# A four-layer gated cross-attention network on one core: loads moved between queues, constants' semaphore divided, a mask and a scale folded, step orders replaced

### Which function is being tuned?

```
x = x + tanh(g_xattn[i]) * xattn_i(norm(x), ctx, ctx)     # i = 0..3
x = x + tanh(g_ffn[i])   * ffn_i(norm(x))

xattn_0: q, k, v = x Wq + bq, ctx Wk + bk, ctx Wv + bv, with NaN -> 0 and values clamped to +-10000
         16 heads of width 8; scores = q k / sqrt(8) + attn_bias; masked to -10000; softmax; out Wo + bo
ffn_0:   8 experts, each takes its 16 best tokens of a sequence
xattn_1: 16 heads of width 64, causal softmax
ffn_1:   x and a 128 x 128 weight rounded to 8-bit integers, then multiplied
xattn_2: 16 heads of width 8, squared ReLU in place of softmax, masked
ffn_2:   31 routed experts (top 3) and a shared one
xattn_3: as xattn_0, without bias and mask
ffn_3:   gate, up and down weights and activations rounded to 4-bit floats in blocks of 16
```

### Which lines change?

All loads that GpSimd issued now stand on SyncE's queue, ahead of the second turn's x and of the second mask, and x is the first load of all. The constants and the first layer's biases stand on ScalarE's queue, and their semaphore is divided in four (ident_in, b0_in, g_in, const_in). VectorE's work on the constants moves behind the first normalisation, with scratch in pT. GpSimd sets its own constant -1/2. In the first attention the factor 8**-0.5 is applied to the keys, in ScalarE's existing scaling by the head mask, and not to the queries, which loses one operation and one buffer pass; the two masked copies of a tile, one for each sequence, become one. The tables of steps are replaced for all engines (their numbers are left out here; all four change throughout).

```diff
--- before.py
+++ after.py
@@ the order tables @@
 ORDER = {
     "pool":
...
@@ -195,8 +195,8 @@
         bank = [ctx.enter_context(nc.psum_tensor(f"bank{i}", [128, 512], F32)) for i in range(8)]
 
         S0 = {n: ctx.enter_context(nc.semaphore(n)) for n in (
-            "const_in", "rhs_in", "w0_in", "wo0_in", "w0f_in", "w1_in", "w2_in", "w2f_in", "w3_in", "w3f_in",
-            "dve0", "consts", "tanh_g", "w_max", "w_max_all", "rhs_q", "w3_q", "prepared")}
+            "const_in", "ident_in", "b0_in", "g_in", "rhs_in", "w0_in", "wo0_in", "w0f_in", "w1_in", "w2_in", "w2f_in", "w3_in", "w3f_in",
+            "dve0", "halves", "consts", "tanh_g", "w_max", "w_max_all", "rhs_q", "w3_q", "prepared")}
 
         ident = sb("ident", [128, 128])
         ident_bf = sb("ident_bf", [128, 128], BF16)
@@ -407,24 +407,49 @@
                 sp.dma_start(u.mask2_raw[:, :, :].rearrange("p t q -> p (t q)"),
                              A["mask2"][:, TILES * S * n:TILES * S * n + TILES * S]).then_inc(u.sem["m2_in"], 16)
 
+            load_x(U[0], 0)
             load_ctx(U[0], 0)
             for i, n in ((1, "k"), (2, "v"), (0, "q")):
                 sp.dma_start(w0[:, i, :], A[f"w0{n}"]).then_inc(S0["w0_in"], 16)
-            load_x(U[0], 0)
-            sp.dma_start(b0[:, 0:1], A["b0q"].unsqueeze(1)).then_inc(S0["w0_in"], 16)
-            sp.dma_start(b0[:, 1:2], A["b0k"].unsqueeze(1)).then_inc(S0["w0_in"], 16)
-            sp.dma_start(bv0[:, :], A["b0v"].unsqueeze(0).to_broadcast([128, 128])).then_inc(S0["w0_in"], 16)
-            for dst, src in ((ident, A["ident"]), (hmask, A["hmask"]), (causal, A["causal"]),
-                             (iota16, A["iota16"]), (sel_c, A["sel_c"]), (bias0, A["bias0"])):
-                sp.dma_start(dst[:, :], src).then_inc(S0["const_in"], 16)
-            sp.dma_start(g_raw[:, 0:4], A["g_xattn"].unsqueeze(0).to_broadcast([128, 4])).then_inc(S0["const_in"], 16)
-            sp.dma_start(g_raw[:, 4:8], A["g_ffn"].unsqueeze(0).to_broadcast([128, 4])).then_inc(S0["const_in"], 16)
+            sp.dma_start(Y.rhsT, A["rhsT"]).then_inc(S0["rhs_in"], 16)
+            for i, n in enumerate(("gate_w", "up_w")):
+                sp.dma_start(Y.w_raw[:, i, :].rearrange("p (c n) -> p c n", c=4), A[n]).then_inc(S0["w3f_in"], 16)
+            sp.dma_start(Y.w_raw[:, 2, :], A["down_w"]).then_inc(S0["w3f_in"], 16)
+            sp.dma_start(s_in[:, 0:1], A["s_in"].unsqueeze(0).to_broadcast([128, 1])).then_inc(S0["w3f_in"], 16)
+            sp.dma_start(s_in[:, 1:2], A["s_in_down"].unsqueeze(0).to_broadcast([128, 1])).then_inc(S0["w3f_in"], 16)
+            load_x(U[1], 0)
+            load_ctx(U[1], 0)
             load_mask0(U[0], 0)
+            load_mask0(U[1], 0)
             sp.dma_start(wo[:, 0, :, :], A["w0o"]).then_inc(S0["wo0_in"], 16)
             sp.dma_start(bo[:, 0, :], A["b0o"].unsqueeze(0)).then_inc(S0["wo0_in"], 16)
-            load_x(U[1], 0)
-            load_ctx(U[1], 0)
-            load_mask0(U[1], 0)
+            sp.dma_start(cw[:, :], A["cw"]).then_inc(S0["w0f_in"], 16)
+            sp.dma_start(w1f0[:, :, :], A["w1f0"]).then_inc(S0["w0f_in"], 16)
+            sp.dma_start(w2f0[:, :, :, :], A["w2f0"]).then_inc(S0["w0f_in"], 16)
+            for i, n in enumerate(("q", "k", "v")):
+                sp.dma_start(w1[:, i, :], A[f"w1{n}"]).then_inc(S0["w1_in"], 16)
+            sp.dma_start(wo1[:, :, :], A["w1o"]).then_inc(S0["w1_in"], 16)
+            for i, n in enumerate(("q", "k", "v")):
+                sp.dma_start(w3[:, i, :], A[f"w3{n}"]).then_inc(S0["w3_in"], 16)
+            sp.dma_start(wo[:, 2, :, :], A["w3o"]).then_inc(S0["w3_in"], 16)
+            sp.dma_start(b3[:, 0:1], A["b3q"].unsqueeze(1)).then_inc(S0["w3_in"], 16)
+            sp.dma_start(b3[:, 1:2], A["b3k"].unsqueeze(1)).then_inc(S0["w3_in"], 16)
+            sp.dma_start(bv3[:, :], A["b3v"].unsqueeze(0).to_broadcast([128, 128])).then_inc(S0["w3_in"], 16)
+            sp.dma_start(bo[:, 1, :], A["b3o"].unsqueeze(0)).then_inc(S0["w3_in"], 16)
+            for i, n in enumerate(("q", "k", "v")):
+                sp.dma_start(w2[:, i, :], A[f"w2{n}"]).then_inc(S0["w2_in"], 16)
+            sp.dma_start(wo[:, 1, :, :], A["w2o"]).then_inc(S0["w2_in"], 16)
+            sp.dma_start(nb2[:, :], A["nb2"].unsqueeze(0).to_broadcast([128, 1])).then_inc(S0["w2_in"], 16)
+            sp.dma_start(wu2[:, 0:31, :], A["wu2"]).then_inc(S0["w2f_in"], 16)
+            sp.dma_start(wd2[:, 0:31, :], A["wd2"]).then_inc(S0["w2f_in"], 16)
+            sp.dma_start(wu2[:, 31, :], A["ws1"]).then_inc(S0["w2f_in"], 16)
+            sp.dma_start(wd2[:, 31, :], A["ws2"]).then_inc(S0["w2f_in"], 16)
+            sp.dma_start(bu2[:, 0:31], A["bu2"]).then_inc(S0["w2f_in"], 16)
+            sp.dma_start(bu2[:, 31:32], A["bs1"].unsqueeze(1)).then_inc(S0["w2f_in"], 16)
+            sp.dma_start(bd2[0:31, :], A["bd2"]).then_inc(S0["w2f_in"], 16)
+            sp.dma_start(bd2[31:32, :], A["bs2"].unsqueeze(0)).then_inc(S0["w2f_in"], 16)
+            sp.dma_start(wr2[:, :], A["wr2"]).then_inc(S0["w2f_in"], 16)
+            sp.dma_start(br2[:, :], A["br2"].unsqueeze(0).to_broadcast([128, 31])).then_inc(S0["w2f_in"], 16)
             load_mask2(U[0], 0)
             load_mask2(U[1], 0)
             load_x(U[0], 1)
@@ -456,12 +481,7 @@
         @block.gpsimd
         def _(pool):
             g = nc.gpsimd
-            pool.dma_start(Y.rhsT, A["rhsT"]).then_inc(S0["rhs_in"], 16)
-            for i, n in enumerate(("gate_w", "up_w")):
-                pool.dma_start(Y.w_raw[:, i, :].rearrange("p (c n) -> p c n", c=4), A[n]).then_inc(S0["w3f_in"], 16)
-            pool.dma_start(Y.w_raw[:, 2, :], A["down_w"]).then_inc(S0["w3f_in"], 16)
-            pool.dma_start(s_in[:, 0:1], A["s_in"].unsqueeze(0).to_broadcast([128, 1])).then_inc(S0["w3f_in"], 16)
-            pool.dma_start(s_in[:, 1:2], A["s_in_down"].unsqueeze(0).to_broadcast([128, 1])).then_inc(S0["w3f_in"], 16)
+            g.memset(mhalf[:, :], -0.5).then_inc(S0["halves"], 1)
 
             def roots(u, c):
                 p = Chain(pool, c.sem("pool"))
@@ GpSimd, the program of slot 1 ahead of its first stage @@
 
             def weights(u, c):
                 yield
-                pool.dma_start(cw[:, :], A["cw"]).then_inc(S0["w0f_in"], 16)
-                yield
-                pool.dma_start(w1f0[:, :, :], A["w1f0"]).then_inc(S0["w0f_in"], 16)
-                yield
-                pool.dma_start(w2f0[:, :, :, :], A["w2f0"]).then_inc(S0["w0f_in"], 16)
...
 
             for u in U:
                 u.pooled = 0
-            pool.wait_ge(S0["consts"], 1)
+            pool.wait_ge(S0["halves"], 1)
             programs = {"prep": weights, "a0": a0, "f0": root_only, "a1": a1, "f1": root_only, "a2": a2,
                         "f2": root_only, "a3": root_only, "f3": root_only}
             weave([stream(u, programs) for u in U], ORDER["pool"])
@@ -582,6 +551,18 @@
 
         @block.scalar
         def _(act):
+            for dst, src in ((ident, A["ident"]), (hmask, A["hmask"])):
+                act.dma_start(dst[:, :], src).then_inc(S0["ident_in"], 16)
+            act.dma_start(b0[:, 0:1], A["b0q"].unsqueeze(1)).then_inc(S0["b0_in"], 16)
+            act.dma_start(b0[:, 1:2], A["b0k"].unsqueeze(1)).then_inc(S0["b0_in"], 16)
+            act.dma_start(bias0[:, :], A["bias0"]).then_inc(S0["const_in"], 16)
+            act.dma_start(causal[:, :], A["causal"]).then_inc(S0["const_in"], 16)
+            act.dma_start(sel_c[:, :], A["sel_c"]).then_inc(S0["const_in"], 16)
+            act.dma_start(bv0[:, :], A["b0v"].unsqueeze(0).to_broadcast([128, 128])).then_inc(S0["b0_in"], 16)
+            act.dma_start(iota16[:, :], A["iota16"]).then_inc(S0["const_in"], 16)
+            act.dma_start(g_raw[:, 0:4], A["g_xattn"].unsqueeze(0).to_broadcast([128, 4])).then_inc(S0["g_in"], 16)
+            act.dma_start(g_raw[:, 4:8], A["g_ffn"].unsqueeze(0).to_broadcast([128, 4])).then_inc(S0["g_in"], 16)
+
             def copy_out(c, use, dst, src=None):
                 yield
                 act.wait_ge(*c.full(use))
@@ -589,7 +570,7 @@
 
             def prep(u, c):
                 yield
-                act.wait_ge(S0["const_in"], 16 * 8)
+                act.wait_ge(S0["g_in"], 16 * 2)
                 act.activation(tg[:, :], g_raw[:, :], ACT.Tanh).then_inc(S0["tanh_g"], 1)
                 for n, (use, dst) in enumerate((("gw", gwq[:, :]), ("uw", uwq[:, :]), ("dw", dwq[:, :, :].rearrange("p c n -> p (c n)")))):
                     yield
@@ -617,15 +598,15 @@
 
             def a0(u, c):
                 yield
-                act.wait_ge(S0["w0_in"], 16 * 6)
+                act.wait_ge(S0["b0_in"], 16 * 3)
                 act.wait_ge(*c.full("k"))
                 act.activation(u.kr, c.bank("k")[:, :], ACT.Identity, bias=b0[:, 1:2]).then_inc(c.takes("k"), 1)
                 yield from copy_out(c, "xnT", u.xnT[:, :])
                 yield
-                act.wait_ge(S0["const_in"], 16 * 8)
```

(80 more changed lines are left out.)

83 lines of the change are left out of this document (15 added, 68 removed).

### What does the profiler show before the change?

How to read it: one execution, slowest core, us unless ns; L and a number is a source line. 1 busy time by engine, 2 the same in 40 slices (tenths; PEclk the granted TensorE clock), 3 DMA queues, 4 the chain that set the end, 5 groups by cost and what they waited for, 6 DMA issues and landing times.

```text
span 1103.9 us, 17553 instructions
## 1 busy us (share of the span) xinstructions
PE 880.6 (80%) x6939; PEld 596.4 (54%) x6943; DVE 650.8 (59%) x1662; ACT 467.8 (42%) x734; POOL 189.3 (17%) x281
## 2 busy tenths in 40 slices
PE   2176798888879998998697578987889999989622
PEld 1054587765754466544474557775665454447411
DVE  4867755343254356577876878446245345357697
ACT  1032344645434454365342246345544644344211
POOL 2521221113220030000112014113310310000100
PEclk8556699998889987899785599999999999999755
DMA  7700000000000000000000000000000000000000
GB/s 214 257 1 10 1 11 2 1 2 3 1 1 2 1 10 1 0 1 10 10 1 1 1 10 2 2 1 1 2 1 1 1 1 1 0 1 1 1 0 19
DMA packets 10450, 16.25 MB, mean 15 GB/s; under 512 B 2849, under 2 KB 7778, under 8 KB 9858
## 3 DMA queue, kind: packets, MB, share of 16 engines
q0 software_dynamic: 2224, 10.04, 2.5%
q1 hardware_dynamic: 8146, 5.11, 1.8%
HBM read 14.09 MB, written 1.05 MB: 14 GB/s over the span
## 4 chain that ended last, share of the span: by engine, by line
PE 61%; DVE 19%; ACT 9%; issue 5%; POOL 4%; DMA 1%; SPq 1%; POOLq 0%; DVEq 0%; ACTq 0%
PE bank L1773 9%; PE bank L1784 9%; PE bank L1477 8%; PE bank L1642 4%; PE bank L1515 3%; PE bank L1469 3%; PE bank L1655 3%; PE bank L1779 2%; PE bank L1501 2%; PE bank L1685 2%; PE bank L1637 2%; ACT pT L588 2%; PE bank L1585 2%; PE bank L1669 2%; POOL rstd L475 2%
## 5 line engine op out<-in xcount | busy, mean ns | idle before, releaser
L1341 DVE TENSOR_TENSOR pT<-bank,e 128x512 f32<-128x512 f32 x128 | 88.2, 689 | 109.2 <-PE bank L1779 98.0
L749 ACT ACTIVATE e<-bank,bu 128x512 f32<-128x512 f32 x128 | 87.2, 688 | 125.1 <-PE bank L1773 123.7
L1773 PE MATMUL bank<-xnT,wu 128*128 128x512 f32 x256 | 134.9, 610 | 0.0
L1784 PE MATMUL bank<-pT,wd 128*128 128x512 f32 x256 | 132.1, 597 | 0.5 <-ACT e L735 0.5
L1477 PEld LDWEIGHTS bank<-vals,pT 128*128 128x128 f32 x768 | 106.9, 222 | 27.7 <-ACT pT L588 16.4
L1477 PE MATMUL bank<-vals,pT 128*128 128x36 f32 x768 | 109.0, 304 | 15.1 <-ACT pT L588 13.6
L668 ACT ACTIVATE arena<-bank 128x512 f32<-128x512 f32 x96 | 56.8, 598 | 92.7 <-PE bank L1642 47.0
L472 POOL TENSOR_SCALAR ve<-mv 128x4 f32<-128x4 f32 x32 | 8.7, 272 | 477.4 <-DVE mv L859 476.7
L588 ACT ACTIVATE pT<-bank 128x512 f32<-128x512 f32 x104 | 58.2, 598 | 63.5 <-PE bank L1469 62.3
L1469 PE MATMUL bank<-ident,e 128*128 128x128 f32 x384 | 64.5, 316 | 24.8 <-ACT e L614 19.1
L1773 PEld LDWEIGHTS bank<-xnT,wu 128*128 128x128 f32 x256 | 47.7, 194 | 52.0 <-issue 50.2
(11 more groups left out here) (301 smaller groups left out, 1640.6 us busy)
## 6 DMA issues: line engine op xcount, KB each, us to landing
wu<-in_wu POOLq DMA_DIRECT2D x1, 1984.0 KB, 9.0
wd<-in_wd POOLq DMA_DIRECT2D x1, 1984.0 KB, 12.1
ctxT<-in_ctxT SPq DMA_DIRECT2D x4, 256.0 KB, 3.1
x<-in_x SPq DMA_DIRECT2D x4, 256.0 KB, 5.2
mask<-in_mask SPq DMA_DIRECT2D x8, 128.0 KB, 3.4
w1f<-in_w1f POOLq DMA_DIRECT2D x1, 1024.0 KB, 5.5
w2f<-in_w2f POOLq DMA_DIRECT2D x1, 1024.0 KB, 7.5
out<-x SPq DMA_DIRECT2D x4, 256.0 KB, 2.3
```

Of the source, the lines that this page charges most:

```text
L749: act.activation(u.hb[:, e % 4, :], c.bank(f"up{e}")[:, :], ACT.Gelu, bias=bu2[:, e:e + 1]).then_inc(c.takes(f"up{e}"), 1)
L1341: v.tensor_tensor(u.hg[:, e % 4, :], c.bank(use)[:, :], u.hb[:, e % 4, :], ALU.mult).then_inc(c.takes(use), 1)
L1773: mm(c.bank(use)[:, :], wu2[:, e, :], u.xnT[:, :], start=True, stop=True).then_inc(c.fills(use), 1)
L1784: mm(c.bank("acc")[:, :], wd2[:, e, :], u.hg[:, e % 4, :], start=e == 0, stop=False).then_inc(c.sem("down"), 1)
```

### What were the times without the change?

| | before |
|---|---|
| median of three runs | 1108.62 us |
| profiled execution | 1105.79 us, span 1103.9 us |
| TensorE busy | 880.6 us (80%) |
| VectorE busy | 650.8 us (59%) |
| ScalarE busy | 467.8 us (42%) |
| GpSimd busy | 189.3 us (17%) |
| chain that ended last | TensorE 61%, VectorE 19%, ScalarE 9%, issue 5%, GpSimd 4%, DMA 1% |
| mean granted TensorE clock | 0.859 of full speed |
| a load of x (256 KB), issue to landing | 5.2 us, median of four |

### What happened to the run time?

The kernel now needs 1.3% less time.

The kernel after takes 1092.36 us (median of four runs, 1091.69 to 1097.05) and the kernel before 1107.78 us (median of four on the same chip). The ratio is 0.9867, 95% interval 0.9835 to 0.9899: faster by 15.4 us. The profiled execution has a span of 1090.5 us, against 1103.9 us.

The account below looks back on a forecast made before the run. The prediction held that two places of the first 60 us carry the case, with TensorE about nine tenths busy in most stretches afterwards. 1108.6 - 7.5 - 7 - 2 gave about 1092 us, range 1078 to 1103 us.

Parts of the forecast that it names:

- three terms of its sum: Gains forecast from 1108.6 us: 7.5 us for the constants, 7 us for GpSimd, 2 us for VectorE work.
- The start, 7 to 8 us: Opening: first projection and normalisation, released at 14.7 us by the last constant, would start at 6 to 7 us.
- GpSimd, 7 of 10 us: Before the first softmax: without loads on GpSimd it starts some 10 us sooner, of which 7 us were counted.
- That only part of these 10 us would count: Opening: VectorE, shared by first slot and weight quantising, is over seven tenths busy, so 7 of 10 us count.
- The folds, 2 us: VectorE: joined predicated copies and dropped query scaling save 5 us of busy time, 2 us of it on the path.
- The tables, nothing: Order of steps in all stages: the new table was counted as nothing.
- The feared loss of 24 us in the long middle: TensorE-bound middle: refitted orders fit worse, losing 1.5 us per stage over 16 stages, ending about 1116 us; slower had chance 0.08.
- 10 MB on SyncE's queue: Second slot: 10 MB of weights on one queue delay its x and masks; part of the slower case, chance 0.08.
- That a lead of the opening is passed on to the end: After the first 60 us: a delay of the opening reaches the end, as both slots run one fixed order.

Follow-up runs that it names:

- one operation more: Kernel before with one small GpSimd copy of four columns added behind the all-reduce, ahead of the loads; ratio 0.9962, median 1103.17 us.

### Why was the prediction right, and where it was not?

The prediction forecast 1092 us; 1092.36 us were measured. What the change removed is waiting in the first 55 us: the start on the constants, and a stall of GpSimd of 10.6 us ahead of the first softmax. The second has another cause than the prediction gave. Of the three terms of its sum the first was larger than it said, the second had about the right size for the wrong reason, and the third was not resolved.

**The start, 7 to 8 us: the place was right, the size somewhat too small in the trace.** It said that TensorE and VectorE wait until 14.7 us for the last of eight constants on one semaphore, and would start at 6 to 7 us once they wait only for what they use. TensorE started at 7.81 us, 6.9 us sooner. But what VectorE did at 14.7 us in the kernel before was its work on the constants; its statistics of x, the start of the normalisation, came at 16.89 us, and after the change at 4.70 us, 12.2 us sooner. GpSimd too had waited for the constants, which the prediction left out. With the constants alone changed, and all loads left on GpSimd, its program moved forward by 10 us (the last issue ended at 33.7 and not 43.8 us), the first exponential came 9.6 us sooner, and the end of the first attention 8.2 us. The timed runs gave about 12 us (ratio 0.9892), interval 6.6 to 17.4, so they do not exclude the 7.5 us of the sum.

**GpSimd, 7 of 10 us: the place was right, the cause was not.** GpSimd subtracts the first maxima of the attention logits, and the first exponential waits for that. The prediction said that the 10.66 us of "issue" ahead of this subtraction, and the 6.6 us ahead of the all-reduce, are GpSimd working off its own transfers. The main cause is another. The trace has a pair of the instruction MODIFY_POOL_CONFIG, read here as a switch of GpSimd's code, ahead of the all-reduce and one ahead of the next ordinary operation. In the kernel before the switch back stood behind 27 loads in program order, at 43.85 us, just as the first maxima came (44.4 us), and cost 10.6 us in full view. In the kernel after it stands at 16.20 us, directly behind the all-reduce, and is over before the maxima at 32.3 us. With all loads left on GpSimd and only one small ordinary operation put between the all-reduce and the loads, the switch took 7.5 us ahead of the loads, the subtraction followed the issue of the last load by 0.02 us, and the last transfer landed only 9.7 us after that: transfers under way do not hold the engine up by themselves.

The kernel before had shown this already. Ahead of the all-reduce GpSimd issued three loads, two of them of 1,024 KB, and took up an ordinary operation 0.4 us behind the last, which landed only at 25.5 us:

```profile
17.43 0.55 POOL L522 DMA_DIRECT2D w1f<-in_w1f  x1
17.97 0.54 POOL L524 DMA_DIRECT2D w2f<-in_w2f  x1
18.89 0.41 POOL L472 TENSOR_SCALAR ve<-mv 128x4 f32<-128x4 f32 x1 [0.39 <-issue]
```

The wait ahead of the all-reduce goes by the switch as well: in the nine kernels the all-reduce began 6.65 to 8.9 us after the switch, but 0.4 to 9.3 us after VectorE's last maxima that it reads, and it stayed with no load of GpSimd's in the stage. The transfers can lengthen the way back: it took 10.6 to 11.1 us in the three kernels with two loads of 1,984 KB among the last ones on GpSimd's queue, and 7.2 us in the one that had these two on SyncE's. Why they do is not shown.

The Trainium skill, in GPSIMD Engine Reference, section Instruction dispatch, states that the first call to a freshly loaded kernel of GpSimd pays about 6 us for loading its code, measured as the gap behind MODIFY_POOL_CONFIG, and that no instruction in the profile stands for the load. The trace agrees, with 6.65 us from the switch to the all-reduce in the kernel before and no GpSimd row in between. The way back costs as much here.

**That only part of these 10 us would count: borne out by the trace.** It said that VectorE, which shares the opening between slot 0 and the quantising of weights, would fill part of it. With the loads of the stage moved and nothing else, the first exponential came 9.6 us sooner and the end of the first attention 6.2 us, and 6.4 us were left at the end; VectorE was busy 29.4 of the 30 us from 30 to 60 us, and 22.2 before. The timed runs gave 10.4 us, interval 6.5 to 14.3, which holds both 7 and 10.

**Adding the terms.** In the opening the two large ones add up: moving the stage's loads brought the first exponential forward by 9.6 us, the constants by 9.6 us, and the changed kernel with the old tables, which has both, by 19.4 us. In the timed runs the single gains, 12, 10.4 and 3.8 us, come to 26 us, and the whole change gave 15.4 us (17 with the old tables). The intervals of the single gains are 4 to 5 us to either side, so how much of these 11 us is real, and where it went, stays open.

**The folds, 2 us: not resolved.** With both folds undone the kernel took 3.8 us more, plus or minus about 5. The prediction counted 5 us of VectorE's busy time; the trace shows 3.2 us, as the joined copy took 1.35 us and not 1.25. Undoing them cost 0.65 us at the end of the first attention and 2.0 us by 684 us; the other 5 us between the two profiled executions lie in stretches without a folded operation, 2.6 us of them in one where the granted clock was 0.77 and not 0.83.

**The tables, nothing: not contradicted.** The tables of steps say which slot each engine serves next. With the old ones the changed kernel took 1090.97 us, ratio 0.9846 against 0.9867, a difference of 0.0021 plus or minus about 0.0054. The feared loss of 24 us in the long middle did not come, nor did the 10 MB on SyncE's queue hold up the second slot: its first attention ended at 127.38 us, at 148.04 us before.

**That a lead of the opening is passed on to the end: only under the old tables.** With one operation more and the old tables it was 4.58 us from 97.5 to 985 us. In the changed kernel 21.7 us of lead at the first exponential became 15.4 us at the end of the first attention and 13.4 us at the end; with the old tables it went from 19.4 to 18.5 and 16.8 us. These are single profiled executions, and the timed runs do not separate these last two kernels.

So the total was met partly by chance: a start that was worth more than its 7.5 us in the opening (9.6 us at the first exponential), a stall for which the loads were the reason only by where they stood, and a lead that shrank by 8.3 us from the first exponential to the end where the sum allowed for 3, came out at the forecast together.

### What carries over to other kernels?

Where GpSimd alternates between ordinary operations and a library operation such as an all-reduce, look for the switch of its code in the trace, and put the first ordinary operation right behind the library operation, in a time in which nothing waits for the engine: one copy of four columns won 4.2 us here (2.1 to 6.2). A label "issue" says only that no wait is recorded; before it is put down to the instructions ahead of it, move one of them and see whether the idle time moves. Give each first reader the semaphore of what it reads, and list all engines that wait for the shared one: here the constants alone let TensorE start 5.5 us sooner, but GpSimd's whole program 10 us, and the first exponential followed GpSimd (9.6 us).

### What did the runs show of the hardware?

- From MODIFY_POOL_CONFIG to the all-reduce lay 6.65 to 8.9 us in all nine kernels. The way back took 7.2 and 7.5 us where it was in view without the largest transfers just ahead of it, and 10.6 to 11.1 us with them. Ahead of the very first ordinary operation of GpSimd the same instruction was followed by 0.1 us of idle time (18.78 to 18.89 us in the kernel before).
- GpSimd issued loads on either side of the all-reduce without a switch between: in the kernel before the first load started at 28.43 us, 0.27 us after the start of the all-reduce.
- A lead or delay from the opening was passed on unchanged through nearly 900 us of two interleaved slots with fixed orders: 4.58 us at 97.5 us and 4.58 us at 985 us in the kernel with one operation more. It then shrank to 2.6 us by the residual at 1038 us: the same 338 matmuls took 41.3 us at a granted clock of 0.92 in the kernel before and 42.9 us at 0.88 in this one, and the next 58 took 10.7 us at 0.71 and 11.1 us at 0.63.
